# Six stages instead of five, tiles 3 and 2 last, with new orders for every engine

### What is the reference?

```python
# x: (2, 1024, 256); HEADS 16, HEAD_DIM 16, LATENT 64
xn = layernorm(x)                                   # no gain, no bias
q = xn @ Wq;  c = xn @ Wkv_down;  k = c @ Wk_up;  v = c @ Wv_up
q, k = rope(q), rope(k)                             # 12 of 16 dims, 4 left as they are
scores = q @ k.T / sqrt(16), causal mask
attn = softmax(scores) @ v
# fp8 e4m3 quantize and dequantize in blocks of 128, s = max|block| / 448
ffn = quant_dequant(xn) @ quant_dequant(weight).T
return x + attn + ffn
```

### What does the change do?

The stages were tiles 0-1, 2-3, 4-5, 6, 7. They are now tiles 0-1, 4-5, 6, 7, 3, 2. A one-tile stage joins the blocks of its own chunk in one quad of its own width: tile 3 is two quads of 256 keys a head, tile 2 one of 128 and one of 256. There is one more "max, high, low, shift, oev, ot, inv, out" and one more store. Some steps move between engines: the eviction of chunk 0's and 1's values and the scaling of chunks 0 and 1 for quantizing go to ScalarE; the centring of chunk 2 and the second copies of chunks 0 and 3 go from ScalarE to GpSimd; "rs.1", "rs.3", "join.3", shifts 4 and 5 and one "oev" are on VectorE. The 14 zero matmuls between the scores stay 14, in other places, and the opening ones are 10 instead of 8. The code of the steps is untouched.

```diff
--- before.py
+++ after.py
@@ -69,7 +69,7 @@
 
 X_LOADS = [(0, 1), (1, 1), (2, 2), (4, 2), (6, 2)]
 STAT_GROUPS = [(0, 2), (2, 6)]
-STAGES = [(0, 2), (2, 2), (4, 2), (6, 1), (7, 1)]
+STAGES = [(0, 2), (4, 2), (6, 1), (7, 1), (3, 1), (2, 1)]
 
 
 def key_blocks(i, u):
@@ -124,35 +124,36 @@
 
 
 PE_STEPS = """
-    warm.8 xt.0 bound fold norm xt.1 A.0 xt.3 xt.2 A.1 A.2 turn.0 A.3 s.0.0.0 s.1.0.0 s.0.0.1 s.1.0.1 turn.1
-    hot.6.t s.3.0.0 s.3.0.1 hot.6.t s.2.1.0 s.2.1.1 s.3.1.0 s.3.1.1 hot.2.t s.2.0.0 turn.2 s.2.0.1 turn.3 shift.0 s.4.0.0 s.4.0.1 t.0.0
-    wt unit s.5.2.1 shift.1 s.5.2.0 t.0.1 s.4.1.0 s.4.1.1 pv.0.0 s.4.2.1 s.4.2.0 t.1.0 s.5.0.0 t.1.1 s.5.1.0
-    s.5.0.1 pv.0.1 s.5.1.1 t.1.2 pv.1.0 xdt.0 t.1.3 ot.0 s.6.3.1 s.6.3.0 shift.2 pv.1.1 s.6.1.0 s.6.1.1 t.2.2
-    s.6.0.0 pv.1.2 pv.1.3 s.6.0.1 t.2.0 ffn.0 t.2.3 s.7.2.0 s.7.2.1 xdt.1 pv.2.0 s.6.2.0 t.2.1 s.6.2.1 t.2.4
-    s.7.0.0 s.7.0.1 t.2.5 pv.2.2 pv.2.3 pv.2.1 shift.3 pv.2.4 t.3.2 s.7.3.0 s.7.3.1 s.7.1.0 t.3.0 pv.2.5 t.3.1
-    s.7.1.1 t.3.3 xdt.2 pv.3.0 pv.3.2 pv.3.1 shift.4 ot.1 pv.3.3 t.4.0 ot.3 ot.2 ffn.1 t.4.1 t.4.2 pv.4.0 ffn.2
-    xdt.3 t.4.3 pv.4.1 ffn.3 pv.4.2 pv.4.3 ot.4"""
+    warm.10 xt.0 fold bound xt.1 norm A.0 xt.3 xt.2 A.1 A.2 A.3 turn.0 hot.5.t s.0.0.0 s.1.0.1 s.1.0.0 s.0.0.1
+    turn.2 turn.1 s.4.0.0 s.4.0.1 hot.5.b s.4.1.0 s.4.1.1 turn.3 s.4.2.1 s.4.2.0 s.5.0.0 shift.0 s.5.0.1 hot.1.t
+    unit s.5.1.1 t.0.0 s.5.1.0 s.5.2.0 t.0.1 s.5.2.1 wt pv.0.0 pv.0.1 s.6.0.0 hot.3.t ot.0 shift.1 s.6.0.1 t.1.0
+    s.6.1.0 xdt.0 s.6.1.1 t.1.1 s.6.3.0 t.1.2 s.6.2.0 s.6.2.1 pv.1.0 t.1.3 s.6.3.1 t.1.4 s.7.0.0 s.7.0.1 pv.1.1
+    pv.1.2 pv.1.3 shift.2 t.1.5 s.7.1.0 t.2.0 s.7.1.1 s.7.2.0 pv.1.4 pv.1.5 ffn.0 s.7.2.1 t.2.1 s.7.3.0 s.7.3.1
+    t.2.2 ot.1 pv.2.0 pv.2.1 t.2.3 shift.3 s.3.0.0 s.3.0.1 t.3.0 s.3.1.0 s.3.1.1 t.3.1 xdt.1 pv.2.2 pv.2.3 t.3.2
+    t.3.3 s.2.0.0 s.2.0.1 shift.4 pv.3.0 pv.3.1 xdt.2 ot.2 s.2.1.1 t.4.0 s.2.1.0 t.4.1 pv.3.2 pv.3.3 shift.5
+    ffn.1 ffn.2 t.5.1 t.5.0 xdt.3 pv.4.0 pv.4.1 ffn.3 ot.3 pv.5.0 pv.5.1 ot.4 ot.5"""
 ACT_STEPS = """
-    early rowmean upsquares root.0 inverse.0 bound squares xt.0 fold xt.1 root.1 inverse.1 xt.3 xt.2 hi.0 dup.0
-    xc.2 val.2 turn.0 hi.1 turn.1 abs.0 hi.3 hi.2 dup.2 abs.w dup.3 turn.2 shift.0 t.0.0 turn.3 shift.1 t.0.1
-    abs.1 t.1.0 oev.0 t.1.1 t.1.2 xdt.0 t.1.3 shift.2 abs.2 t.2.2 oev.1 t.2.0 t.2.3 xdt.1 t.2.1 t.2.4 t.2.5
-    shift.3 abs.3 t.3.2 t.3.0 oev.2 t.3.1 t.3.3 store.0 shift.4 oev.3 t.4.0 t.4.1 t.4.2 t.4.3 oev.4"""
+    rowmean upsquares early root.0 squares inverse.0 xt.0 bound fold xt.1 val.0 xt.3 root.1 xt.2 inverse.1 hi.0
+    val.1 val.2 turn.0 hi.2 hi.1 dup.2 vq.0 turn.2 hi.3 abs.w turn.1 abs.0 turn.3 shift.0 vq.1 t.0.0 t.0.1 abs.1
+    oev.0 shift.1 t.1.0 xdt.0 t.1.1 t.1.2 t.1.3 t.1.4 shift.2 t.1.5 abs.2 t.2.0 oev.1 t.2.1 t.2.2 shift.3 t.2.3
+    t.3.0 t.3.1 oev.2 xdt.1 t.3.2 abs.3 t.3.3 t.4.0 t.4.1 t.5.1 t.5.0 oev.4 oev.5 store.2 store.1 store.4"""
 DVE_STEPS = """
-    set stats.0 stats.1 center aggr.0 aggr.1 square.0 cube.0 amax.0 stats.2 stats.3 aggr.2 power rstd.0 stats.4
-    aggr.3 fit stats.5 aggr.4 scales.0 scale.0 stats.6 stats.7 aggr.5 aggr.6 aggr.7 amax.w prod.0 square.1
-    value.0 cube.1 rstd.1 sum.0 scales.1 scale.w val.1 amax.1 prod.1 val.0 value.1 qinv.w prod.2 sum.1 qinv.0
-    value.2 prod.3 s.0.0.0 value.3 s.0.0.1 s.1.0.0 s.1.0.1 max.0 high.0 s.3.0.0 low.0 s.3.0.1 s.2.1.0 s.2.1.1
-    s.3.1.0 s.2.0.0 s.3.1.1 s.2.0.1 val.3 max.1 scale.1 high.1 unfit low.1 s.4.0.0 s.4.0.1 wt unit qinv.1 amax.2
-    s.5.2.1 s.5.2.0 s.4.1.0 s.4.1.1 s.4.2.1 s.4.2.0 s.5.0.0 s.5.1.0 s.5.0.1 s.5.1.1 max.2 scale.2 high.2 low.2
-    qinv.2 inv.0 ot.0 s.6.3.1 s.6.3.0 amax.3 s.6.1.0 s.6.0.0 s.6.1.1 s.6.0.1 ffn.0 s.7.2.0 s.7.2.1 s.6.2.0
-    s.6.2.1 scale.3 qinv.3 max.3 out.0 high.3 low.3 s.7.0.1 s.7.0.0 s.7.3.0 s.7.3.1 s.7.1.0 s.7.1.1 max.4 high.4
-    low.4 xdt.2 inv.1 ot.1 inv.3 inv.2 ot.3 ffn.1 ot.2 ffn.2 xdt.3 ffn.3 out.2 inv.4 ot.4 out.4"""
+    set stats.0 stats.1 aggr.0 center aggr.1 square.0 cube.0 amax.0 stats.2 rstd.0 stats.3 stats.4 stats.5 power
+    fit scale.0 aggr.2 aggr.3 stats.6 aggr.4 scales.0 qinv.0 aggr.5 stats.7 aggr.6 aggr.7 prod.0 amax.w value.0
+    square.1 sum.0 unfit cube.1 scale.w rstd.1 scales.1 qinv.w amax.1 prod.1 prod.2 value.1 value.2 prod.3 sum.2
+    val.3 value.3 s.0.0.0 s.1.0.1 s.1.0.0 s.0.0.1 max.0 high.0 scale.1 low.0 s.4.0.0 s.4.0.1 s.4.1.0 s.4.1.1
+    s.4.2.1 s.4.2.0 s.5.0.0 qinv.1 s.5.0.1 unit s.5.1.1 s.5.1.0 s.5.2.0 s.5.2.1 wt max.1 high.1 low.1 s.6.0.0
+    inv.0 amax.2 ot.0 s.6.0.1 s.6.1.0 s.6.1.1 scale.2 s.6.3.0 rs.1 s.6.2.0 s.6.2.1 s.6.3.1 max.2 high.2 low.2
+    qinv.2 s.7.0.0 s.7.0.1 s.7.1.0 s.7.1.1 s.7.2.0 ffn.0 s.7.2.1 s.7.3.0 s.7.3.1 inv.1 max.3 high.3 low.3 ot.1
+    amax.3 s.3.0.0 s.3.0.1 s.3.1.0 scale.3 s.3.1.1 max.4 qinv.3 high.4 low.4 s.2.0.0 s.2.0.1 shift.4 rs.3 xdt.2
+    s.2.1.1 inv.2 s.2.1.0 ot.2 max.5 high.5 low.5 shift.5 ffn.2 ffn.1 oev.3 xdt.3 out.1 inv.3 ffn.3 ot.3 join.3
+    inv.4 out.2 ot.4 inv.5 ot.5 out.4 out.5"""
 POOL_STEPS = """
-    xc.0 xc.1 tab.0 rs.0 tab.1 lo.0 tab.2 tab.3 lo.1 dup.1 vq.0 vq.w sum.2 sum.3 units lo.2 raise.w lo.3 add.w
-    round.w raise.0 sxw.0 add.0 vq.1 round.0 xc.3 raise.1 vq.2 add.1 raise.2 round.1 rs.2 join.0 vq.3 add.2 rs.1
-    round.2 raise.3 sxw.1 sxw.2 add.3 round.3 join.1 rs.3 out.1 sxw.3 join.2 join.3 out.3"""
-
-OUT_STEPS = "out.1 out.2 out.3 out.4"
+    xc.0 tab.0 xc.1 xc.2 dup.0 tab.1 tab.2 lo.0 tab.3 vq.w sum.1 dup.1 lo.2 lo.1 sum.3 dup.3 units raise.w lo.3
+    add.w raise.0 round.w add.0 rs.0 round.0 raise.1 xc.3 sxw.0 sxw.1 rs.2 vq.2 add.1 raise.2 add.2 sxw.2
+    round.1 round.2 join.0 vq.3 out.0 raise.3 add.3 round.3 join.2 sxw.3 join.1 out.3"""
+
+OUT_STEPS = "out.0 out.3 out.5"
 
 
 def steps(text):
```

### Where does the old version spend its time?

How to read it: one execution, slowest core, us unless ns; L and a number is a source line. 1 busy time by engine, 2 the same in 40 slices (tenths; PEclk the granted TensorE clock), 3 DMA queues, 4 the chain that set the end, 5 groups by cost and what they waited for, 6 DMA issues and landing times.

```text
span 56.5 us, 1842 instructions; the slowest of 8 cores (56.2 to 56.5 us)
## 1 busy us (share of the span) xinstructions
PE 50.1 (89%) x639; PEld 31.8 (56%) x639; DVE 44.0 (78%) x145; ACT 38.7 (68%) x76; POOL 39.8 (70%) x94
## 2 busy tenths in 40 slices
PE   1999999979989999779998989999999999899710
PEld 0336599958857646455593454455448586567300
DVE  3326599898999997999999999999993985615540
ACT  1995971689606292319639998889998995899300
POOL 4785607228099969606999679993199999999820
PEclk9999999999999999999999999999999999999999
DMA  0398760000000000000000000000000020002031
GB/s 0 95 346 64 254 243 8 0 0 6 6 12 0 0 0 0 0 0 0 0 6 12 0 0 0 0 12 0 0 0 0 12 46 0 0 0 49 9 66 27
DMA packets 2264, 1.79 MB, mean 32 GB/s; under 512 B 1232, under 2 KB 1872, under 8 KB 2256
## 3 DMA queue, kind: packets, MB, share of 16 engines
q1 hardware_dynamic: 1840, 1.43, 10.5%
q10 hardware_dynamic: 416, 0.26, 1.5%
HBM read 1.43 MB, written 0.26 MB: 30 GB/s over the span
## 4 chain that ended last, share of the span: by engine, by line
PE 37%; POOL 18%; DVE 14%; ACT 12%; issue 8%; DMA 6%; SPq 1%; DVEq 0%; POOLq 0%; ACTq 0%
PE ps L1149 16%; PE ps L1128 8%; DMA xs<-x 6%; POOL scaled L600 5%; PE ps L1077 5%; ACT probs L751 4%; DVE stats L806 4%; POOL split L452 3%; POOL summed L610 3%; POOL rot L448 2%; PE ps L1181 2%; ACT split L708 2%; PE ps L1160 2%; POOL raised L441 1%; PE ps L1091 1%
## 5 line engine op out<-in xcount | busy, mean ns | idle before, releaser
L882 DVE TENSOR_REDUCE block_max<-ps 128x2 f32<-128x512 f32 (+1 forms) x40 | 23.1, 631 | 1.5 <-PE ps L1077 1.3
L751 ACT ACTIVATE probs<-ps,exp_scale 128x1024 f32<-128x1024 f32 (+1 forms) x20 | 19.7, 1033 | 2.6 <-PE ps L1128 2.6
L1077 PE MATMUL ps<-qk 48*128 48x256 f16 (+1 forms) x80 | 11.6, 260 | 0.6 <-DVE split L907 0.6
L1149 PE MATMUL ps<-probs,v_sb 128*17 128x128 f32 (+1 forms) x216 | 10.6, 311 | 0.0
L1128 PE MATMUL ps<-qk 50*128 50x128 f16 (+1 forms) x108 | 8.1, 235 | 0.5 <-ACT probs L751 0.4
L600 POOL TENSOR_TENSOR scaled<-xc,qinv 128x256 f32<-128x256 f32 x8 | 4.8, 621 | 3.0 <-DVE qinv L942 3.0
L1077 PEld LDWEIGHTS ps<-qk 48*128 48x128 f16 x80 | 5.0, 94 | 3.3 <-DVE block_max L882 1.5
L1034 PE MATMUL ps<-wfold,xt_sb 128*128 128x192 f32 x32 | 6.0, 331 | 0.4 <-ACT xt_sb L489 0.4
L1149 PEld LDWEIGHTS ps<-probs,v_sb 128*17 128x17 f32 x216 | 4.7, 96 | 2.8 <-issue 1.1
L620 POOL TENSOR_TENSOR quantized<-summed,raised 128x256 bf16<-128x256 f32 (+1 forms) x9 | 6.1, 696 | 0.2
L610 POOL TENSOR_TENSOR summed<-scaled,raised 128x256 f32<-128x256 f32 (+1 forms) x9 | 6.1, 693 | 0.0
(11 more groups left out here) (134 smaller groups left out, 104.1 us busy)
## 6 DMA issues: line engine op xcount, KB each, us to landing
xs<-x SPq DMA_DIRECT2D x3, 256.0 KB, 5.9
xs<-x SPq DMA_DIRECT2D x2, 128.0 KB, 3.4
weights<-wqkv ACTq DMA_DIRECT2D x1, 192.0 KB, 3.3
out<-out_sb SPq DMA_DIRECT2D x2, 64.0 KB, 2.0
table_sb<-table SPq DMA_DIRECT2D x1, 112.0 KB, 5.9
w_sb<-wffn SPq DMA_DIRECT2D x1, 64.0 KB, 5.6
out<-out_sb ACTq DMA_DIRECT2D x1, 64.0 KB, 1.7
out<-out_sb SPq DMA_DIRECT2D x2, 32.0 KB, 1.5
```

What stands on the lines that cost most here:

```text
L751: nc.scalar.activation(probs[:, k % PR, :, 0:w].rearrange("p (g b) n -> p b g n", b=PAIR_HEADS), ps[:, low:high + 1:high - low, 0:PAIR_HEA ...
L882: nc.vector.tensor_reduce(block_max[:, i, bank_heads(b), u], words(e, PAIR_HEADS * n * P).rearrange("p (h n) -> p h n", h=PAIR_HEADS), axi ...
L1077: ins = nc.tensor.matmul(to[:, g * w:(g + 1) * w], qk[rows, i // CT, 1, g, q0:q0 + P], qk[rows, u, 0, g, 0:w], start=not has_diagonal, sto ...
L1149: ins = nc.tensor.matmul(ps[32 * h:32 * h + VC, O_BANK, at:at + n * P], v_sb[:, j + m, h, :], probs[:, k % PR, h, m * n * P:(m + 1) * n * ...
```

### How long did it take before?

| what | value |
|---|---|
| time, median of 3 runs | 59.12 us |
| the profiled execution's own time | 58.28 us |
| its span, slowest core | 56.5 us (all cores 56.2 to 56.5) |
| PE busy (matmul) | 50.1 us (89%), 639 instructions |
| DVE busy | 44.0 us (78%), 145 instructions |
| ACT busy | 38.7 us (68%), 76 instructions |
| POOL busy | 39.8 us (70%), 94 instructions |
| chain that ended last | PE 37%, POOL 18%, DVE 14%, ACT 12%, issue 8%, DMA 6% |
| granted TensorE clock | 0.994 to 1.0 on all cores |

### Did it help?

New time over old: 1.027, so slower.

| | before | after |
|---|---|---|
| time, median | 58.86 us (4 runs, 58.55 to 59.46) | 60.19 us (4 runs, 60.08 to 60.57) |
| ratio, 95% interval | | 1.027 (1.019 to 1.036) |
| profiled execution: time, span of the slowest core | 58.28, 56.5 us | 60.08, 58.1 us |
| spans of the eight cores | 56.2 to 56.5 us | 56.7 to 58.1 us |

A forecast was written before the change was run, and what follows sets the result against it. VectorE and ScalarE were taken to limit the attention in turns. Exponentials from 28.5 us, 17.9 us of them, about 4 us other work and 1 us gaps end near 51.4 instead of 52.44, gaining 1.0: 58.1 us, range 56.9 to 59.5.

The forecast's parts named there:

- Behind the last reduction stand one wide and one narrow exponential instead of four, up to 2.3 us less: Tail after the last score reduction: exponentials of 1.81 us where there were 4.14, up to 2.3 us less.
- The second stage's exponentials start near 28.5 us and the last one ends near 51.4: ScalarE: exponentials from the second stage on start about 28.5 us; the last ends near 51.4 us instead of 52.44.
- the rest of the stretch: ScalarE besides 17.9 us of exponentials: evictions, absolute values and sums about 4 us, gaps about 1 us.
- The gain holds if the last reduction still ends near 45.8 us; part is lost as ScalarE starts the second stage later: Twelve reductions of tiles 4-5, some 7.7 us, precede the second stage's exponentials, where eight passed; the last reduction stays near 45.8 us.
- some 1.5 us of small work for the sixth stage: VectorE: extra maximum, reciprocal and output work, about 1.5 us, most of it in idle places near the end.
- The output comes 2.1 us behind the last exponential, as before: End of the kernel: the output came 2.1 us after the last exponential before; the prediction gave no change to it.
- GpSimd loses about 1.7 us of work and doesn't hold the end back: GpSimd: about 1.7 us less work, and it should not hold the end back.
- What follows the last addition is the same: End of the span after the last output addition: the prediction had no term for it.
- the gain of 1.0 us at the last exponential: ScalarE's last exponential ending near 51.4 us instead of 52.44, a gain of 1.0 us.
- The strongest way to the other side was a backlog of exponentials past 53 us, 60.4 us: ScalarE idles until 30 us or more, exponentials end after 53 us, two outputs crowd the close; slower by over 2%: 0.13.

### Why was the prediction wrong?

The forecast was 58.1 us with a range up to 59.5; it measured 60.19 against 58.86, a ratio of 1.027.

**The main cause.** VectorE's program grew by 15 recorded instructions (173 to 188, waits among them), and with that a transfer of 8 KB of instructions fell 1.2 to 1.5 us behind the last output addition, among the packets of the last stores. It takes 0.4 to 1.6 us, and 9 packets of the last store, as many as one of the 16 DMA engines would carry, come only behind it. From the last addition to the end of the span it takes 3.38 us in the mean of eight cores instead of 1.91: +1.47 us. Some 1.1 us of that is the wait of the 9 packets (the other packets end 1.41 us behind the last addition, the 9 at 2.51), 0.25 us the later end of the others, which ended at 1.16 before, and 0.1 us lies behind the last packet. Three runs show it from three sides. With one store issued 2 us earlier, so that the last one was through as the transfer began or up to 0.25 us ahead of it, the kernel took as long as before (ratio 0.999) and the gap was 2.02 us. With 14 useless memsets in VectorE's opening the transfer came some 2.5 us earlier, the gap was 2.26 us and the ratio 0.990 (on a chip where the kernel before was slower, so the gap is the better measure). With three stores put one behind the other at the end of the kernel before, which has no such transfer, nothing changed (0.997). Open is why the transfer takes up to 1.6 us there and 0.3 to 0.6 us elsewhere: with the store issued earlier and through, it took up to 1.39 us too.

The Trainium skill, "Runtime: NRT & Kernel Launch", section "Instruction fetch mechanics", says that each engine's program is streamed in blocks through a DMA queue of its own and calls the cost of crossing a block "mostly hidden". The streaming agrees with the trace: a fourth transfer on queue 14, which moves with VectorE's program. That queue wasn't VectorE's alone, as two of its four transfers didn't move with the 14 memsets. The blocks here were 8,192 bytes on that queue and 16,384 on queue 8, and at the end of this kernel the cost wasn't hidden. The Trainium skill, "DMA: Bandwidth & Descriptors", section "Issuing engines are not separate DMA queues", says that DMAs started by ScalarE, SyncE or GpSimd run on the same 16 engines and interleave, whoever started them. The trace agrees in so far as putting all stores on SyncE's queue didn't help (1.029); behind the transfer of instructions, though, 9 packets of a store waited to its end.

**Step by step.**

- *Behind the last reduction stand one wide and one narrow exponential instead of four, up to 2.3 us less.* Right: from the last stage maximum to the last output addition it went from 8.64 to 6.42 us, 2.22 us less.
- *The second stage's exponentials start near 28.5 us and the last one ends near 51.4.* The end is nearly right, 51.60 us, and in part by luck: they started at 29.57 us, 1.1 later, and beside the exponentials (18.0 us, forecast 17.9) the rest of the stretch was 4.0 us and not 5.
- *The gain holds if the last reduction still ends near 45.8 us; part is lost as ScalarE starts the second stage later.* It ended at 47.8 us. In the mean of eight cores 0.87 us of the delay come from the opening and 1.01 from VectorE itself, which idled less than before, so that ScalarE's late start didn't hold it. The first score reduction started 0.87 us later. Two reorderings meet at the first turn, which began at 14.77 us instead of 13.39. GpSimd's low parts of chunk 0 end at 14.67 us instead of 13.29: they stand behind tables that wait for the second group's scales (13.20 us instead of 12.14), and behind one table more. And TensorE now makes the products of all four chunks before the turn, without a gap until 14.9 us, where those of the last chunk came behind it. Which of the two holds it isn't shown, as neither order was tried alone. Two zero matmuls less in the opening left the first reduction where it was (16.61 against 16.55 us). From the first reduction to the last maximum VectorE then took 1.01 us longer. It has 29.6 us of work there instead of 28.0, and 1.5 us idle instead of 2.1. The forecast put some 1.5 us of small work for the sixth stage, most of it into idle places near the end; VectorE's work grew by 2.7 us in all, 1.6 of it here, and some of the extra steps (a sixth maximum, a shift eviction, row scales) stand between the reductions of a full engine. No run tried these steps apart.
- *The output comes 2.1 us behind the last exponential, as before.* It was 2.76 us: two evictions, two transposes and four output additions now stand there.
- *GpSimd loses about 1.7 us of work and doesn't hold the end back.* Right but for the size: its work fell from 39.8 to 38.4 us, and GpSimd has no share in the chain that ended last.
- *What follows the last addition is the same.* This was never a term of the sum: the gain of 1.0 us at the last exponential was taken for the gain of the whole. It is the step that failed: 1.91 us became 3.38. The forecast gain would have been too large even with the old end. In the mean of eight cores the last exponential came 0.95 us earlier, but the way from there to the last addition took back 0.6 us (2.74 instead of 2.14), which leaves the -0.34 us of the computation, some 0.6% of the time; the kernel with the earlier store, whose end was still 0.1 us longer than before, measured 0.999.
- *The strongest way to the other side was a backlog of exponentials past 53 us, 60.4 us.* The time was near that figure by chance and by another way: the second stage's exponentials started at 29.57 us, the last one ended at 51.60, and there was no backlog.

### What carries over to other kernels?

Read the end of a short kernel as a stretch of its own: last computation, last store issue, last packet, end. When a change moves work to the end and lengthens an engine's program, look in the DMA queue rows for one more transfer of instructions and at what is under way when it comes. If it meets the last stores, issue what is ready earlier, or shift the transfer by a few instructions; the two took 1.4 and 1.1 us off the end here without touching the computation. The second is fragile: with 17 such instructions in the kernel before, a transfer appeared at its end that it hadn't had.

### What did the runs show of the hardware?

- A transfer of 8,192 B of instructions took 0.31 to 0.57 us with 14 memsets added to the changed kernel or 17 to the kernel before, where it began 1.2 us before to 0.7 us behind the last addition. Beginning 1.16 us or more behind it, it took 0.31 to 1.39 us with no store left, and up to 1.87 us among five stores (the changed kernel with two zero matmuls less). With stores under way 9 packets came only at its end, or 18 with all stores on one queue.
- VectorE's program of 188 recorded instructions had the transfer 1.16 us or more behind its last addition; 14 instructions more ahead moved it 2.5 us earlier, and 17 more in a program of 173 made it appear. Three stores behind each other on one queue at the end of the kernel before, at 0.38 to 0.48 us an issue, cost nothing by themselves.
